# Prologue of a two-layer kernel: a store moved to another DMA queue, matmuls split into column halves, small loads moved ahead of large ones

### What does this kernel compute?

```python
x = x + _L0_ffn_ref(_L0_cond_ref(x, cond, conv_weight, c_weight, side), gate, kernel, bias, lora_A, lora_B, ...)
x = x + _L1_ffn_ref(_L1_cond_ref(x, cond, W0, b0, W1, b1, W2, b2, weight, bias_k), Wq, Wr, aux_keys, aux_values, Wvd, Wvu, ...)
# _L0_cond: a grouped 9-tap convolution of x (32, 128, 2048)
out = lax.conv_general_dilated(x, weight, ..., feature_group_count=4)   # the "taps"
# _L0_ffn: a 2048x2048 projection with adapters gathered by gate, 8 batches
A_eff = jnp.einsum('bn,nri->bri', gate, lora_A)          # "first gathering" -> scr["la"]
B_eff = jnp.einsum('bn,nor->bor', gate, lora_B)          # "second gathering" -> scr["lb"]
# _L1_cond: 8 expert matrices mixed for each of the 32 samples
agg_w = jnp.einsum('bk,koi->boi', att, weight[..., 0])   # "mixed weights" -> scr["agg"]
# _L1_ffn: top-8 of 512 keys, their values through two matrices
aux_out = einsum('bsk,bskh->bsh', w, aux_values[top_idx]) @ Wvd.T @ Wvu.T
#   aux_values @ Wvd.T is computed once -> scr["vp"] ("values")
```

### Which lines change?

Three edits, all in `prologue`. SyncE now waits for `zeroed` and issues the 36 taps' loads ahead of the loads of `avT` (4 MB) and `wvd` (1 MB). The four stores of the mixed weights move from SyncE's queue to ScalarE's, ahead of the second gathering's stores there. Each matmul of the first gathering, which had 128 columns of weights and 64 moving columns, becomes two with 64 columns of weights each, written to the lower and the upper half of the same PSUM columns' partitions.

```diff
@@ block.sync
             sp.dma_start(scr["crow"], crow[:, :]).then_inc(stored, 16)
+            sp.wait_ge(zeroed, 3)
+            load_taps(sp, a, taps, taps_in)
             sp.dma_start(avT[:, :, :], a["avT"].rearrange("(k p) n -> p k n", p=P)).then_inc(av_in, 16)
             sp.dma_start(wvd[:, :, :], a["wvdT"].rearrange("(k p) v -> p k v", p=P)).then_inc(av_in, 16)
-            sp.wait_ge(zeroed, 3)
-            load_taps(sp, a, taps, taps_in)
             sp.wait_ge(stored, 16)
             for u in range(2):
                 load_ctx(sp, scr, crow_row, crow_in, u, u)
             for u in range(2):
                 load_x(sp, a, xb, x_in, u, u)
-            sp.wait_ge(ag_ok, PIECES)
-            for g in range(WKG):
-                sp.dma_start(scr["agg"][:, g * PIECES * BANK:(g + 1) * PIECES * BANK],
-                             bout[g * N:(g + 1) * N, :, :].rearrange("n t c -> n (t c)")).then_inc(gst, 16)
             sp.wait_ge(soft, 8)
@@ block.scalar
             act.activation(ex[:, :], lg[:, :], ACT.Exp, bias=nmx[:, 0:1]).then_inc(soft_act, 1)
+            act.wait_ge(ag_ok, PIECES)
+            for g in range(WKG):
+                act.dma_start(scr["agg"][:, g * PIECES * BANK:(g + 1) * PIECES * BANK],
+                              bout[g * N:(g + 1) * N, :, :].rearrange("n t c -> n (t c)")).then_inc(gst, 16)
@@ block.tensor, lora_a(kc)
                 for j in range(NJ):
-                    mm = pe.matmul(ps[4 + kc % 2][:, j * B * RI:(j + 1) * B * RI], loraA[:, j, kc * P:(kc + 1) * P],
-                                   G[:, :], start=True, stop=True)
+                    for v in range(2):
+                        mm = pe.matmul(ps[4 + kc % 2][64 * v:64 * (v + 1), j * B * RI:(j + 1) * B * RI],
+                                       loraA[:, j, kc * P + 64 * v:kc * P + 64 * (v + 1)], G[:, :],
+                                       start=True, stop=True)
                 mm.then_inc(fa_mm, 1)
```

### What did one profiled run look like?

How to read it: one execution, slowest core, us unless ns; L and a number is a source line. 1 busy time by engine, 2 the same in 40 slices (tenths; PEclk the granted TensorE clock), 3 DMA queues, 4 the chain that set the end, 5 groups by cost and what they waited for, 6 DMA issues and landing times. The chain is left out here.

```text
span 2775.3 us, 40168 instructions
## 1 busy us (share of the span) xinstructions
PE 2680.1 (97%) x14804; PEld 2290.2 (83%) x14804; DVE 1394.7 (50%) x2528; ACT 676.2 (24%) x1187; POOL 282.0 (10%) x256
## 2 busy tenths in 40 slices
PE   6599999899999999999999999999997999999998
PEld 4499999788888888887888888888887999999997
DVE  2377776233433334345443333333336676676766
ACT  0000000122222222223222222222223444444443
POOL 0155655000000000001000000000001000000000
PEclk9799999999999999999999999999999999999999
DMA  7666665432333333335333233333344443434443
GB/s 221 209 227 236 227 230 182 136 111 105 126 119 124 107 117 119 112 127 216 120 127 126 103 116 117 124 119 111 118 140 175 156 162 138 166 149 166 151 150 123
DMA packets 131148, 409.88 MB, mean 148 GB/s; under 512 B 28536, under 2 KB 51584, under 8 KB 105328
## 3 DMA queue, kind: packets, MB, share of 16 engines
q1 hardware_dynamic: 85136, 201.45, 21.8%
q10 hardware_dynamic: 30528, 137.38, 12.1%
q0 software_dynamic: 15424, 70.22, 7.6%
HBM read 264.95 MB, written 144.05 MB: 147 GB/s over the span
## 5 line engine op out<-in xcount | busy, mean ns | idle before, releaser
L1002 PE MATMUL bank<-khi,proj_chi 128*128 128x512 f32 x2048 | 812.3, 397 | 13.6 <-DVE proj_clo L821 13.6
L1002 PE MATMUL bank<-klo,proj_chi 128*128 128x512 f32 x2048 | 806.4, 394 | 0.0
L1002 PE MATMUL bank<-khi,proj_clo 128*128 128x512 f32 x2048 | 647.1, 397 | 0.0
L821 DVE TENSOR_TENSOR proj_clo<-raw,proj_chi 128x512 fp32r<-128x512 f32 x256 | 176.3, 689 | 604.7 <-ACT proj_chi L805 603.0
L1002 PEld LDWEIGHTS bank<-khi,proj_chi 128*128 128x128 f32 x2048 | 385.5, 188 | 105.2 <-issue 13.7
L1002 PEld LDWEIGHTS bank<-klo,proj_chi 128*128 128x128 f32 x2048 | 385.5, 188 | 95.2
L1002 PEld LDWEIGHTS bank<-khi,proj_clo 128*128 128x128 f32 x2048 | 385.4, 188 | 94.6
L805 ACT ACTIVATE proj_chi<-raw 128x512 fp32r<-128x512 f32 x256 | 161.3, 632 | 1087.3 <-PE bank L1002 758.9
L452 PE MATMUL bank<-taps,conv_e 128*128 128x128 f32 x2048 | 248.5, 280 | 7.5 <-DVE conv_e L511 4.8
L452 PEld LDWEIGHTS bank<-taps,conv_e 128*128 128x128 f32 x2048 | 235.9, 193 | 18.9 <-issue 11.9
L1168 PE MATMUL bank<-wh,zh 128*128 128x288 f32 x1024 | 227.2, 303 | 0.6 <-DVE zl L1363 0.6
(11 more groups left out here) (196 smaller groups left out, 2933.3 us busy)
## 6 DMA issues: line engine op xcount, KB each, us to landing
raw<-scr_ct SPq DMA_DIRECT2D x64, 1024.0 KB, 5.0
xb<-in_xph SPq DMA_DIRECT2D x32, 1024.0 KB, 8.2
scr_ct<-conv_ct ACTq DMA_DIRECT2D x32, 1024.0 KB, 5.3
proj_yo<-in_x SPq DMA_DIRECT2D x64, 512.0 KB, 3.6
scr_z<-proj_zo ACTq DMA_DIRECT2D x64, 512.0 KB, 2.7
scr_yz<-proj_yo ACTq DMA_DIRECT2D x64, 512.0 KB, 2.6
raw<-scr_z SPq DMA_DIRECT2D x32, 1024.0 KB, 4.8
att_yz<-scr_yz POOLq DMA_DIRECT2D x32, 1024.0 KB, 5.1
```

The lines of the kernel that those rows point to most:

```text
L821: dve.tensor_tensor(clo[:, s, :], craw[u % 2][:, s, :], chi[:, s, :].bitcast(F32), ALU.subtract).then_inc(c_lo, 1)
L1002: mm = pe.matmul(out[h][:, :], lhs[:, kc, :], rhs[:, kc, h * BANK:(h + 1) * BANK], start=(kc == 0 and lhs is chi and rhs is khi), stop=(kc ...
```

### How long did it take before?

| | us |
|---|---|
| median of 3 runs (lowest, highest) | 2779.08 (2778.58, 2780.98) |
| the profiled execution | 2777.03 |
| its span in the trace | 2775.3 |
| PE busy in the span | 2680.1 (97%) |
| DVE busy | 1394.7 (50%) |
| ACT busy | 676.2 (24%) |
| convolution's first instruction (DVE L511) at | 118.88 |
| PE busy in 64 to 92 us | 0.0 |

### Faster or slower?

The kernel needs nearly the same time, 0.47% less.

| | before, us | after, us |
|---|---|---|
| median of 5 runs each (lowest, highest) | 2779.11 (2778.58, 2780.98) | 2766.22 (2765.60, 2767.81) |
| the profiled execution's span | 2775.3 | 2766.1 |
| convolution's first instruction on VectorE at | 118.88 | 106.88 |

The ratio is 0.9953, 95% interval 0.9938 to 0.9968: 12.9 us faster, where 35 were forecast. The convolution starts 12.0 us earlier, so what was gained lies in the prologue. It is 37% of what was forecast.

A forecast was written before the change was run, and what follows sets the result against it. The prologue's TensorE chain was taken as the bound: removing the 28.9 us hole and halving the first gathering, mostly lost to the values' wait, gave 37 us less, 35 with contention. Predicted 2744 us, 2737 to 2756.

The forecast's parts named there:

- The path: Prologue: one chain through TensorE ending at 118.88 us, when the convolution starts; savings reach the end one for one.
- The hole: Mixed weights' stores, ready at 32.7 us, left at 75.62; leaving at about 33 removes TensorE's 28.9 us idle.
- The halves: First gathering: two halves load side by side, 14 us instead of 27.8, ending near 46; most lost to the new wait.
- The sign for it: First gathering: 217 ns a record with 64 moving columns against the values' products' 114 with 128, so weight loads set it.
- The new wait: Values' loads behind 31.89 us of taps' issue ending at about 44; both loads in at about 60, products about 61 to 77.
- contention for the transfers: Prologue's total saving: 37 us less in the sum, 35 with some contention.
- The second limit: Prologue's end, forecast at 81 us: the first gathering's stores must land by then too; no time given for them.

### Why was the prediction wrong?

The measured gain is 12.9 us instead of 35 because the issue of the taps' 36 small loads, put ahead of the values' loads on SyncE's in-order queue, took 56.9 us instead of the 31.9 of the kernel before. The values' loads left at 69.1 us and TensorE waited 33.0 us for them: the 28.9 us that TensorE had lost behind the mixed weights' stores, and that the change gave back, were lost again here. With the taps' loads issued by GpSimd, and nothing else changed, the kernel took 2749.1 us instead of 2766.2.

- **The path.** The forecast said that the prologue is a chain whose savings reach the end one for one. That held within a microsecond: the convolution started 12.0 us earlier and the time fell by 12.9. With the taps on GpSimd it started 18.1 us earlier than in the changed kernel, and the time was 17.1 us less.
- **The hole.** It said that the mixed weights' stores would leave at about 33 us and VectorE's wait would vanish. They left at 32.5 and it did. Made alone, this edit took the kernel from 2780.1 to 2771.0 us, 9.0 and not 28.9: SyncE's own chain of taps, x and stores ended last instead. The taps' move alone gave 3.9, and both together without the halves 14.0 (2766.1).
- **The halves.** It gave the first gathering 14 us, ending near 46, and said that most of this would be lost to the wait for the values. It took 13.8 us and ended at 45.4. Not most but all of it was lost: with whole columns in the changed kernel the time was 2766.1 us against 2766.2. From 36.7 to 39.3 us VectorE copied a bank of the first gathering every 0.85 us (16 records), where it copied one every 1.71 us (8 records) in the kernel before: the halves take half the time. The records start in pairs 7 ns apart, a pair every 107 ns, where single ones started every 213 ns; which two make a pair the trace does not name. The clock rose at 39.9 us, which gave about 2 us more. The Trainium skill, "TensorE: Matmul & The Clock Gate", section "Part 3: Packing small matmuls — row/col tiling", says that matmuls placed on different parts of the array run concurrently. By that rule, the trace agrees, with its pairs 7 ns apart.
- **The sign for it.** The forecast held that weight loads set the first gathering's pace, because a record with 64 moving columns took 217 ns and one of the values' products, with 128, 114 ns. These two were at different clocks. The first gathering ran ahead of the trace's first clock record, a rise at 62.6 us, and the second gathering's records just ahead of that rise came at 2.7 per us, against 2.5 at a granted clock of 0.50 (1.2 GHz) and 5.0 at 1.00 (2.4 GHz) later on. In the changed kernel the values' products took 213 ns a record while the granted clock was 0.50, up to 91 us, and 112 ns at 1.00 after it. At the slow clock 64 and 128 moving columns thus cost the same 213 ns. The conclusion, that the moving columns do not set the pace, stands on this, and not on the two figures compared. That the halves would take half the time was an estimate from the shape of the work, and it measured right.
- **The new wait: the step that failed.** The forecast read the taps' issue as a fixed 31.89 us and moved it from 41.3 to 12.2, ending at 44. It measured 56.9 us and ended at 69.1, 25 us late. The stretch that it was moved into was not a quiet one: in the kernel before, the issue of the one load that stood there, `wvd`, had taken 28.4 us, which the forecast did not look at. In the changed kernel that load's issue took 5.0. Every later step was about right in length and 25 us late: values in 17.6 us after the first issue (forecast 16), products of 16.6 us, the first 4.3 at a granted clock of 0.50 after the idle time (forecast 16, with a slow start), a tail of copy and taps of 3.5 us, and an end at 106.9 instead of 81.
- **Why the issue grew.** In these runs the issue's length went with what was in flight. With no store on ScalarE's queue the taps' issue took 41.2 us, behind the adapters' 8 MB; with 2 MB of stores on ScalarE's queue beside it, 50.7; with 4 MB, 56.9. When nothing large was moving, each load took about 0.65 us. GpSimd issued all 36 in 19.8 us in that same stretch. The forecast weighed contention for the transfers (2 us) but not for the issue. The Trainium skill, "DMA: Bandwidth & Descriptors", section "Queues, rings and completion order", says that a DMA engine goes round-robin between the queues that have work for it, a packet at a time. The traces agree that a second queue's stores slow the first: with the values' loads ahead of the taps, their 4 MB landed at 50.4 us in the kernel before, at 56.4 with the first 2 MB of stores moved to ScalarE's queue, and at 62.3 with the halves as well, where the other 2 MB left on it at 50.4. That the engines took turns, rather than shared in some other way, no run here shows.
- **The second limit.** The forecast said in one sentence that the first gathering's stores must land by the end, and gave them no time. They left at 86.4 us, behind the taps too. With the values' loads put first again the values' products ended at 82.2 instead of 103.3, and the kernel still took 2768.7 us, since those stores left at 88.6 and the last one after them landed at 107.0. Thus another order of the loads removes TensorE's wait and not the loss: as long as SyncE issues the taps, those stores leave after them.

What is open: what in the queue makes an issue wait. The load of `wvd`, 2048 rows of 512 bytes, held SyncE for 28 to 38 us when issued at 13 us and for 5.0 when issued at 69.9, one tap of 16 KB for up to 13.9, and two loads of 64 KB for 15; no run separates bytes, rows and requests outstanding. One regularity may help: in the three kernels with the values' loads ahead of the taps, the taps' first issue was held until 50.2, 57.1 and 62.5 us, and the values' 4 MB landed at 50.4, 56.4 and 62.3. That moving the taps costs GpSimd's stream nothing is shown for this kernel alone, where it is idle.

### What carries over to other kernels?

The time that an engine takes to issue DMAs is no constant to be moved about: read it together with what is in flight on its own queue and on the others, and count small loads at their length in the busiest stretch that they are moved into. Before reordering one in-order queue, list everything that stands behind the moved block, stores included; if two of them end close together, putting one first only makes the other last. Look too at what is held up in the stretch that you move a block into: in the kernel before, it was the issue of another load. A faster piece of TensorE work is worth nothing while a load ends the wait after it, as the halves showed: nothing in the changed kernel, and 2 to 3 us with the taps on GpSimd, where they let a block of stores leave earlier. And before you compare two kinds of matmul by their time per record, see that both ran at the same clock.

### What did the runs show of the hardware?

- Stores on ScalarE's queue lengthen issues on SyncE's. In the changed kernel three issues of taps from 53.0 to 59.2 us, while 2 MB of stores were leaving, took 1.8 to 2.2 us each; from 62 to 68 us, 0.60 each. A run of 16 KB loads is bound by its issue: 25 GB/s at a DMA busy share of 0.17.
- The granted clock of the trace and the matmuls' pace disagree early in the program. In the kernel before, stretches of the same view for the same instruction, the second gathering's matmuls:

```profile
59.80:63.10 3.30, 3.30 (x9) 0.77 (x8) 0.42 (x1) 0.00 (x0) 0.00 (x0) 1.00 0.14 22
92.00:96.00 4.00, 3.97 (x10) 1.19 (x12) 1.51 (x3) 0.00 (x0) 0.00 (x0) 0.50 1.03 417
97.00:100.00 3.00, 3.00 (x15) 0.67 (x12) 2.16 (x4) 0.00 (x0) 0.00 (x0) 1.00 1.04 415
```

  Records per us, with those cut by the stretch's edges: 2.7 at a granted clock of 1.00, 2.5 at 0.50, 5.0 at 1.00. The first stretch runs at the pace of 1.2 GHz though the view says full speed. That is an inference from the pace, and the first change that this trace records, at 62.6 us, is a rise to full speed. In these traces the granted clock ahead of the first recorded change is not to be trusted. In the changed kernel, where that first rise comes at 39.9 us, the second gathering's 32 records took 7.6 us, 4.2 per us, from 45 us on.
- The same pace change stands in the values' products, the same instruction throughout. Two stretches of the changed kernel:

```profile
86.70:91.00 4.30, 4.28 (x20) 4.28 (x21) 0.00 (x0) 0.00 (x0) 0.00 (x0) 0.50 0.95 349
91.00:103.40 12.40, 12.34 (x110) 12.15 (x109) 0.02 (x1) 0.00 (x0) 0.00 (x0) 1.00 1.00 392
```

  TensorE had been idle for 33.0 us ahead of them, and the clock had fallen in that time, at 57 us. The products took 16.62 us; in the kernel before, at 1.00 throughout, 14.56.
- Two halves of 64 weight columns took half the time of one matmul of 128: the first 32 records of halves took 1.98 us, the first 16 whole ones 3.68. Over the whole stage it was less than half, 11.6 us busy for 27.8, as the clock rose within it: later blocks of 32 records took about 1.2 us.
